# The shared expert's tiles, one round of experts earlier

## The edit

Round r now takes the shared expert's tile r + 1 where it took tile r. Round 0 gets tile 1, and round 7 has none. The order within a round is as it was, as are the three slots. The special cases of the first and last rounds change accordingly on every engine; in the last round GpSimd, ScalarE and TensorE no longer draw the end of tile 7 ahead of the last two pairs.

```diff
@@ -558,13 +558,10 @@
                 held(pool, added, 16 * (pairs + t) + 16, carry_p)
                 pool.sem_inc(s_added, 1)
 
-            def expert_turn(q, pair, r, more):
-                first = isinstance(pair, int) and r == 0
-                last = isinstance(pair, int) and r == ROUNDS - 1
-                shared = not first and q >= (2 if last else ROUND - 1)
-                if shared and not (last and q == 3):
-                    add_shared(r, pair)
-                tiles = 1 if first else r + shared
+            def expert_turn(q, pair, r, more=True, last=False):
+                if q == ROUND - 1 and not last:
+                    add_shared(r + 1, pair)
+                tiles = TILES if last else r + 1 + (q == ROUND - 1)
                 pool_done(y_ev, pair)
                 pool_done(list_out_cp, pair)
                 nc.gpsimd.indirect_dma_start(
@@ -586,13 +583,11 @@
 
             pool.wait_ge(h_out, 16 * TILES)
             add_shared(0, 0)
-            for q in range(ROUND):
-                expert_turn(q, q, 0, True)
-            with pool.Fori(1, ROUNDS - 2) as r:
+            with pool.Fori(0, ROUNDS - 2) as r:
                 for q in range(ROUND):
-                    expert_turn(q, ROUND * r + q, r, True)
+                    expert_turn(q, ROUND * r + q, r)
             for pair in range(EPAIRS - 2 * ROUND, EPAIRS):
-                expert_turn(pair % ROUND, pair, pair // ROUND, pair + ROUND + 1 < EPAIRS)
+                expert_turn(pair % ROUND, pair, pair // ROUND, pair + ROUND + 1 < EPAIRS, pair + ROUND >= EPAIRS)
 
             pool.dma_start(out[0:TOK, :].rearrange("(p r) n -> p (r n)", p=TOK // 8),
                            out[ALL:ALL + TOK, :].rearrange("(p r) n -> p (r n)", p=TOK // 8),
@@ -787,37 +782,30 @@
             def expert_turn(q, p, r):
                 if not isinstance(p, int) or p + 1 < EPAIRS:
                     gated(q + 1, p + 1)
-                first = isinstance(p, int) and r == 0
-                if q == ROUND - 1 and not first:
-                    s_result(r)
+                shared = not isinstance(p, int) or r + 1 < TILES
+                if q == ROUND - 1 and shared:
+                    s_result(r + 1)
                 if not isinstance(p, int) or p + 2 < EPAIRS:
                     turned(q + 2, p + 2)
                 result(q, p)
-                if first:
+                if not shared:
                     return
                 if q == 0:
-                    s_gated(r, 0)
+                    s_gated(r + 1, 0)
                 elif q == 1:
-                    s_turned(r, 0)
-                    s_gated(r, 1)
+                    s_turned(r + 1, 0)
+                    s_gated(r + 1, 1)
                 elif q == 2:
-                    s_turned(r, 1)
+                    s_turned(r + 1, 1)
 
             turned(0, 0)
             gated(0, 0)
             turned(1, 1)
-            for q in range(ROUND):
-                expert_turn(q, q, 0)
-            with act_.Fori(1, ROUNDS - 1) as r:
+            with act_.Fori(0, ROUNDS - 1) as r:
                 for q in range(ROUND):
                     expert_turn(q, ROUND * r + q, r)
-            for q in range(2):
+            for q in range(ROUND):
                 expert_turn(q, EPAIRS - ROUND + q, ROUNDS - 1)
-            gated(ROUND - 1, EPAIRS - 1)
-            s_turned(ROUNDS - 1, 1)
-            s_result(ROUNDS - 1)
-            for q in (2, 3):
-                result(q, EPAIRS - ROUND + q)
 
 
         @block.vector
@@ -1189,18 +1177,16 @@
                 turned(q, p)
                 if looped or p + 1 < EPAIRS:
                     gated((q + 1) % ROUND, p + 1, r + (q + 1) // ROUND, looped or p + 1 + ROUND < EPAIRS)
-                if q < 2 and (looped or r > 0):
-                    s_gated(r, q)
-                if q == 1 and (looped or 0 < r < TILES - 1):
-                    columns_of(r + 1)
+                if q < 2 and (looped or r + 1 < TILES):
+                    s_gated(r + 1, q)
+                if q == 1 and (looped or r + 2 < TILES):
+                    columns_of(r + 2)
 
             for q in range(ROUND):
                 take_list(q, q)
             columns_of(1)
             gated(0, 0, 0, True)
-            for q in range(ROUND):
-                expert_turn(q, q, 0)
-            with v.Fori(1, ROUNDS - 2) as r:
+            with v.Fori(0, ROUNDS - 2) as r:
                 for q in range(ROUND):
                     expert_turn(q, ROUND * r + q, r)
             for p in range(EPAIRS - 2 * ROUND, EPAIRS):
@@ -1518,21 +1504,22 @@
 
                 if p + 1 < EPAIRS:
                     gate_up((q + 1) % ROUND, p + 1)
-                if q == ROUND - 1 and r > 0:
-                    s_down(r, 1)
+                shared = r + 1 < TILES
+                if q == ROUND - 1 and shared:
+                    s_down(r + 1, 1)
                 inner(q, p)
                 if p + 2 < EPAIRS:
                     rows((q + 2) % ROUND, p + 2, r + (q + 2) // ROUND)
 
-                if q < ROUND - 1 and r > 0:
+                if shared:
                     if q == 0:
-                        s_gate_up(r, 0)
+                        s_gate_up(r + 1, 0)
                     elif q == 1:
-                        s_inner(r, 0)
-                        s_gate_up(r, 1)
-                    else:
-                        s_inner(r, 1)
-                        s_down(r, 0)
+                        s_inner(r + 1, 0)
+                        s_gate_up(r + 1, 1)
+                    elif q == 2:
+                        s_inner(r + 1, 1)
+                        s_down(r + 1, 0)
                 down(q, p)
 
 
@@ -1540,17 +1527,8 @@
             rows(0, 0, 0)
             gate_up(0, 0)
             rows(1, 1, 0)
-            for p in range(EPAIRS - 2):
+            for p in range(EPAIRS):
                 expert_turn(p % ROUND, p, p // ROUND)
-            p, t = EPAIRS - 2, ROUNDS - 1
-            gate_up(3, p + 1)
-            inner(2, p)
-            s_inner(t, 1)
-            s_down(t, 0)
-            s_down(t, 1)
-            inner(3, p + 1)
-            down(2, p)
-            down(3, p + 1)
 
 
 _INS = ['x', 'x_cols', 'w_tok', 'b_tok', 'gb1', 'g2', 'b2', 'wq_t', 'wk_t', 'wv_t', 'wo_t', 'gamma', 'beta', 'gate_t',
```

## The computation

```python
logits = x @ gate_w.T                      # 64 experts, 6 for each token, capacity 64
scores = softmax(logits)
topk_w, topk_i = top_k(scores, 6)
buf[expert, slot] = x[token]               # dispatch
g = einsum("ech,ehi->eci", buf, w_gate)    # 512 -> 352
u = einsum("ech,ehi->eci", buf, w_up)
y = einsum("eci,eih->ech", silu(g) * u, w_down)    # 352 -> 512
routed = (y[expert, slot] * topk_w).sum(6 choices)
shared = (silu(x @ sw_gate) * (x @ sw_up)) @ sw_down   # 512 -> 704 -> 512
out = h + routed + shared
```

## Baseline

| | before |
|---|---|
| median of 3 runs | 764.78 us (749.41 to 766.51) |
| the profiled execution's own time | 760.14 us |
| span of its profile | 758.5 us |
| TensorE (PE) busy | 643.7 us, 85% |
| VectorE (DVE) / ScalarE (ACT) / GpSimd (POOL) busy | 35% / 21% / 18% |
| DMA moved | 186.65 MB, mean 246 GB/s |
| granted TensorE clock, mean | 0.954 |

### Its profile

How to read it: one execution, slowest core, us unless ns; L and a number is a source line. 1 busy time by engine, 2 the same in 40 slices (tenths; PEclk the granted TensorE clock), 3 DMA queues, 4 the chain that set the end, 5 groups by cost and what they waited for, 6 DMA issues and landing times.

```text
span 758.5 us, 10034 instructions
## 1 busy us (share of the span) xinstructions
PE 643.7 (85%) x3508; PEld 315.1 (42%) x3508; DVE 266.4 (35%) x666; ACT 157.0 (21%) x313; POOL 139.7 (18%) x129
## 2 busy tenths in 40 slices
PE   5888999998997776799999888998988978988930
PEld 1334445445445353345444434444534434534510
DVE  1796576888776656021111111111201201201100
ACT  1023413413423224121121111111111111111100
POOL 1022112102112020222220220221121211211120
PEclk9898999999998889799999999999999999999985
DMA  9891352111023423789999999999999999999846
GB/s 289 250 377 52 106 202 79 27 53 52 26 97 103 147 82 122 240 297 371 373 368 347 345 368 352 329 358 382 357 347 360 361 347 355 353 357 351 282 74 104
DMA packets 36857, 186.65 MB, mean 246 GB/s; under 512 B 5547, under 2 KB 5675, under 8 KB 23891
## 3 DMA queue, kind: packets, MB, share of 16 engines
q1 hardware_dynamic: 26851, 161.99, 58.9%
q0 software_dynamic: 9968, 24.14, 13.9%
HBM read 169.20 MB, written 18.87 MB: 248 GB/s over the span
## 4 chain that ended last, share of the span: by engine, by line
DMA 45%; PE 32%; DVE 11%; issue 5%; ACT 4%; POOL 1%; ACTq 0%; SPq 0%; DVEq 0%; POOLq 0%
DMA ring<-in_w_down 13%; DMA H<-in_w_up 9%; DMA ring<-in_w_gate 9%; PE bank L1225 8%; DMA wmem<-in_w_rest 8%; PE bank L1491 5%; PE bank L1239 5%; PE bank L1359 4%; PE bank L1513 2%; DVE st_h L848 2%; DMA ring<-in_w_up 1%; DMA out<-work,list_out 1%; PE bank L1308 1%; DMA ring<-in_w_rest 1%; PE bank L1324 1%
## 5 line engine op out<-in xcount | busy, mean ns | idle before, releaser
L1491 PE MATMUL bank<-ring,work 128*64 128x352 f32 x704 | 114.5, 474 | 17.2 <-DMA ring<-in_w_up 12.5
L1225 PE MATMUL bank<-wmem,work 128*120 128x512 f32 x256 | 115.0, 604 | 2.5 <-DVE wmem L939 1.8
L570 POOL DMA_INDIRECT out<-work,list_out x32 | 51.0, 1594 | 272.4 <-issue 219.0
L1181 DVE COPY work<-bank 128x256 f32<-128x256 f32 x32 | 13.6, 425 | 238.9 <-PE bank L1499 238.9
L1491 PEld LDWEIGHTS bank<-ring,work 128*64 128x64 f32 x704 | 52.3, 140 | 81.5 <-issue 52.6
L1359 PE MATMUL bank<-wmem,work 128*120 128x352 f32 x256 | 78.7, 460 | 0.0
L526 POOL TENSOR_TENSOR work<-work,seen 120x480 f32<-120x480 f32 x32 | 38.2, 1224 | 186.5 <-ACT work L667 186.5
L1225 PEld LDWEIGHTS bank<-wmem,work 128*120 128x120 f32 x256 | 46.2, 185 | 61.1 <-issue 58.4
L1513 PE MATMUL bank<-ring,work 128*64 128x512 f32 (+1 forms) x264 | 61.6, 600 | 6.5 <-DMA ring<-in_w_rest 3.2
L1491 PE MATMUL bank<-H,work 128*64 128x352 f32 x320 | 50.5, 461 | 10.6 <-DMA H<-in_w_up 8.6
L1359 PEld LDWEIGHTS bank<-wmem,work 128*120 128x120 f32 x256 | 45.5, 183 | 25.3 <-issue 0.3
(11 more groups left out here) (137 smaller groups left out, 647.8 us busy)
## 6 DMA issues: line engine op xcount, KB each, us to landing
ring<-in_w_gate SPq DMA_DIRECT2D x22, 1408.0 KB, 9.4
ring<-in_w_up SPq DMA_DIRECT2D x22, 1408.0 KB, 9.6
ring<-in_w_down SPq DMA_DIRECT2D x22, 1024.0 KB, 12.2
H<-in_w_gate SPq DMA_DIRECT2D x10, 1408.0 KB, 9.9
H<-in_w_up SPq DMA_DIRECT2D x10, 1408.0 KB, 9.8
wmem<-in_w_down SPq DMA_DIRECT2D x10, 1024.0 KB, 12.1
ring<-in_w_rest SPq DMA_DIRECT2D x22, 384.0 KB, 10.2
work<-in_x SPq DMA_DIRECT2D x8, 480.0 KB, 5.9
```

Source lines behind the costliest of these rows:

```text
L570: nc.gpsimd.indirect_dma_start(out=out, out_offset=bass.IndirectOffsetOnAxis(ap=list_out[:, q:q + 1], axis=0), in_=ys[q], in_offset=None, ...
L1225: ins = pe.matmul(b[0:TILE, 0:cols], of[:, c, :], w[:, c, :], start=(c == 0), stop=(c == n - 1))
L1491: ins = pe.matmul(bank[b][CAP * h:CAP * h + CAP, 0:I], xgT[i][:, c, CAP * h:CAP * h + CAP], w[:, h, c, :], start=(c == 0), stop=(c == KH - 1))
```

## Timing with the edit

Run time went up by 1.4%.

| | before | after |
|---|---|---|
| median | 762.22 us (4 runs) | 767.23 us (4 runs) |
| ratio to the kernel before, undisturbed runs | | 1.0143, 95% interval 1.0088 to 1.0198 |
| profiled execution, its own time | 760.14 us | 766.02 us |
| its span | 758.5 us | 764.4 us |
| first transpose of the experts | 306.35 us | 306.48 us |

The kernel became slower by 1.4%. The ratio leaves disturbed runs out, so it is not the quotient of the medians. The dense part ended at the same time in both profiles; the merge, the one transfer that follows the last add, was issued 6.5 us later.

The account below looks back on a forecast made before the run. The prediction took the weight stream to bound the expert phase, with TensorE's 15.4 us lag absorbed. Losing the tile's add from the tail lets the final scatter leave 4.4 us earlier: 760 us from 764.78, range 749 to 768.

Parts of the forecast that it names:

- a small gain: Whole kernel: 760 us from 764.78; chances 0.10 faster by over 2%, 0.84 within 2%, 0.06 slower by over 2%.
- the weight stream bounds the expert phase: Expert phase: four pairs take about as long as their weights, at 351 to 372 GB/s, with or without a shared tile.
- TensorE's lag of 15.4 us in round 0 is absorbed: Round 0: the moved tile puts TensorE 15.4 us behind; later waits eat it, the stream held up at most one or two us.
- the way to 776 us: Rival: slots free 15.4 us later in round 0, stream stands still, never recovers; about 776 us. Slower by over 2%: 0.06.
- the end moves with the last product: Tail: without the tile's add, the final scatter leaves soon after the last product, at about 729.5 us instead of 733.87.
- 4.4 had been forecast: Tail: the final scatter leaves 4.4 us earlier once the tile's add no longer stands ahead; the merge behind it is the same.
- the last weights at 725.35 us: End of the stream: the last product's weights land at 725.35 us whatever TensorE did before; that product already waits 1.53 us.

Follow-up runs that it names:

- The two comparisons: The unchanged kernel after against the kernel before, measured twice: 767.23 against 762.22 us, ratio 1.0143; once more, 768.84 against 757.25 us, ratio 1.0154.
- The second profile of the kernel after: The kernel after, unchanged, profiled once more in an execution of 772.07 us; its repeat runs measured 768.84 us, ratio 1.0154 to the kernel before.

## Looking back

### Why the forecast of a small gain was wrong

**The main cause.** GpSimd adds every result to the output one at a time, each behind the landing of the one before, 39 adds from the first pair to the merge, some 11 us each while weights stream. After the change the first adds, from 331.90 us on, still wait for their results; from the fourth, at 366.79 us, up to the last at 740.44 none does, and the last stands 15.9 us behind its result. Moving the shared expert's tiles takes no add out of it. It only put 4.90 us of TensorE's work, and more in the two turns that follow, ahead of the first results, so the chain began 4.4 us later, and that lateness was not made up. With the seven tiles' results stored elsewhere and not added, the same kernel took 752.79 in place of 767.23 us (0.9891 of the kernel before in place of 1.0143). With tile 1 computed behind the first products it took 761.42 us (1.0038), and its merge, counted from the experts' first transpose, came at 434.35 us: 433.93 in the kernel before, 440.32 after the change.

**That the weight stream bounds the expert phase.** This was half of it. The stream did move 351 to 372 GB/s in the kernel before, but GpSimd's chain was beside it all the time. There was a sign of it in the kernel before: pair 3's result was ready at 353.18 us and its scatter left at 362.28, 9.1 us later; pair 11's left 16.7 us later, and behind the first no scatter left less than 2.1 us after its result. The forecast gave GpSimd's queue no time of its own ahead of the last adds, and the engine's low busy share (18%) hides it: GpSimd was not busy while it waited for its own transfers, and was not free either. The same queue holds the gathers, which fetch a pair's rows, so a late chain makes these late too. TensorE's waits over the whole span (us in total, times, longest), one line of the kernel before and one of the kernel after:

```profile
PE bank L1491 <- DMA ring<-in_w_up: 12.5, 9, 2.3
```

```profile
PE bank L1464 <- DMA work<-table,list_in: 20.0, 6, 5.6
```

By this view TensorE waited for weights in the expert phase of the kernel before, and not for gathered rows. After the change it waited 20.0 us for gathered rows, and for the experts' weights only 2.8 us, once, at the last product. So there the chain, and not the stream, also held up the work in the middle.

**That TensorE's lag of 15.4 us in round 0 is absorbed.** Right as far as the stream goes, and so the way to 776 us did not happen. The stream moved 370 and 380 GB/s from 325 to 365 us, TensorE's waits for weights shrank, and the last product began at 721.14 us, 4.2 us earlier than before.

**That the end moves with the last product.** This step failed. The forecast took the tail as two scatters behind the add of the tile's result, and let the final scatter leave at about 729.5 us, soon after the last product, once that add is gone. It left at 740.44 us. The add was not gone: it went to the queue earlier, and three scatters were still to be issued when the last result came. With the tiles' adds out of both kernels, the changed one is faster by 4.7 us in the medians (752.79 against 757.49), where 4.4 had been forecast. That the size agrees is luck. The forecast held the last weights at 725.35 us, whatever TensorE did before, and took the whole gain from the add that leaves the tail. The kernel before with seven adds fewer has just that, and its merge came 2.4 us sooner. In the changed kernel the last weights landed earlier, and the last product began at 721.14 us.

**The term that was missing.** The sum had nothing for the delay of the first results in round 0. It costs 4.4 us at the first add, in both profiles of the kernel after (of executions of 766.02 and 772.07 us). The 38 links that follow added 2.1 us in the first (408.54 against 406.41 us) and 8.3 in the second (414.66). The kernel before with unread matmuls ahead of its first products, and no tile moved, had its fourth add 18.5 us late and its merge 13.7 us late; its last result was 9.2 us late as well, so only 4.5 us of that are surely the chain's.

**What bounds each kernel.** In the kernel before the weight stream and the chain of adds lay close together: one add more in its chain cost 5.7 us at the merge (766.22 us, ratio 1.0116), and seven adds fewer gained 2.4 us there (757.49 us, 0.9964, not clear of the noise). After the change the chain decides: seven adds fewer gained 15.1 us, and then TensorE waited for weights again and not for gathered rows.

**Why each add waits.** Adds of neighbouring pairs can touch the same rows of the output. The Trainium skill, "DMA: Bandwidth & Descriptors", section "Rules for kernel authors", says that nothing holds the bytes between the read and the write of an accumulating transfer, so that another write to them can be lost, and that one has to wait for the earlier one's semaphore. The kernel does so; no run here dropped that wait for the same rows.

**What stays open.** The profiles of the first comparison account for 6.4 us. The two comparisons say 1.43% (0.88 to 1.98) and 1.54% (0.84 to 2.23), which is 11 or 12 us in the middle; only the lower ends, 0.88% and 0.84%, come down to 6.7 and 6.4 us. The second profile of the kernel after has its merge 12.6 us behind that of the kernel before, 8.3 us of it from the links, but its execution was the longest of six. Whether the links are longer on the mean after the change isn't settled. The granted clock does not seem to be the cause: its mean over an execution lay at 0.945 to 0.957 in runs of the kernel before and at 0.930 to 0.940 in the last six of the kernel after, but with tile 1 behind the first products it was as low, 0.932 to 0.944, and the ratio was 1.0038.

### What to carry to other kernels

Before work is moved, make the list of every queue in which one transfer waits for the landing of the one before, and multiply its links by the time from issue to landing; if that is near the length of the phase, it is a second bound, whatever the busy share of its engine. Compare when a result is ready with when its transfer leaves: a distance that grows is a chain that falls behind. Look also at what else stands in that queue: here the gathers, for which TensorE came to wait. In front of such a chain, what counts is how early its first link starts and how many links it has; here work that ended 4.2 us sooner elsewhere gave nothing.

### What the runs showed of the hardware

An add took longer from issue to landing while weights streamed. From the profile after, the indirect adds by their line, and the tiles' adds in the table of DMA issues (median, us):

```profile
DMA to landing us min/median/max: 4.7/9.9/12.2
```

```profile
out<-work POOLq DMA_DIRECT2D x8, 240.0 KB, 9.3
```

The 28 indirect adds issued up to 713 us took 8.3 to 12.2 us, the four from 722 us on, when the last weights had landed, 4.7 to 4.9: the same transfer in about half the time. By the fit in the Trainium skill ("DMA: Bandwidth & Descriptors", section "Anatomy of one DMA — SWDGE (gpsimd) path", about 2.0 us and the bytes at 436 GB/s) 240 KB would take an estimated 2.6 us; the page does not say that the fit is for accumulating transfers, and the measured times are longer, with the stream and without it.

The experts' first transpose came at 301.66 to 309.33 us in eight profiles, though what runs up to there is nearly the same program in all. That is 7.7 us, nearly half of the 17 us by which the first runs of the kernel before differed, and the reason to count from a common event when two profiles are compared.
